# Transposing MLP activations and query numerators by DMA through DRAM instead of on TensorE, in an attention and FFN layer on eight cores

## Chip, cores, metric

One Trainium2 chip, eight NeuronCores, one launch. The metric is device time in microseconds of the slowest core, as the median of several runs. A profile is one more execution, taken by the hardware profiler and read on its slowest core.

## What is computed

One layer on `x` of shape (4, 4096, 1024), in float32, cut to what matters:

```python
def attn(h):                       # h = layernorm(x)
    q = softmax((h @ Wq.T + bq) @ Wfq.T + bfq, axis=-1)   # over all 1024 features
    k = softmax((h @ Wk.T + bk) @ Wfk.T + bfk, axis=-1)
    v = h @ Wv.T + bv
    scores = q_h @ k_h.T           # 16 heads of 64
    return (scores / scores.sum(-1, keepdims=True)) @ v_h
def bitlinear(a, w):               # a rounded to 8 bits per row, w to -1, 0, 1
    return act_quant(a) @ weight_quant(w).T
x = x + attn(layernorm(x))
y = layernorm(x)
x = x + bitlinear(silu(bitlinear(y, w_gate)) * bitlinear(y, w_up), w_down)   # 1024 -> 4096 -> 1024
```

`act_quant` scales each row by 127 over its largest magnitude and rounds; `weight_quant` divides by the mean magnitude of the whole matrix, rounds and clips. There is no softmax over keys, so attention needs only the sum over keys of k times v per head.

## The kernel before

Each core takes half of the rows of one of the four sequences as queries: 16 tiles of 128 rows (`TQ`). For keys it goes over all 32 tiles (`TKV`). Every engine has its own list of instructions, written out by the Python program in the order in which that engine runs them (`pe`, `dv`, `ac`, `gp`, `sp`, L217 to L230); tokens (`at(...)`) become waits on semaphores. So an instruction that waits holds up all that stands behind it on its engine. All DMAs are issued by SP.

**Start.** Products of weight pairs (L421, L401) are formed and weights cast.

**Attention slots**, one for each key tile i (loop at L495 on TensorE, L837 on VectorE, L1075 on ScalarE). TensorE transposes the normalised input (`pe_xt`, L437), forms the V product, the K product and the running sum of k times v (`pe_kv`, L455). In slots 16 to 26 it also forms the query logits of one own tile (`pe_q`, L477). The query side goes on so: VectorE adds the bias and takes the maximum (`dv_tq`, L759), ScalarE takes exp, which gives the numerators `eq` (`ac_eq`, L1066), TensorE transposes them in eight blocks of 128x128 (`pe_qt`, L446), VectorE copies them out of PSUM (`dv_qte`, L738), and SP stores them to DRAM as `s_eqT` (`store_eq`, L642), from where they come back as `eld` when the FFN needs them (`load_eld`, L657). The numerators need not be normalised: the context product has a column that sums them. Five query tiles (`DEFER`) are left to the last slot and the transition (`late_q`).

**Weights.** The FFN weights come in units of 1 MB (`unit_load`, L304). A first pass sums magnitudes on ScalarE (`unit_ac`, L319), for the mean; a second loads each unit again, scales and rounds it on POOL (`unit_gp`, L311) and takes the sign as fp8 on ScalarE. Gate and up weights are finished in the attention slots. The last 24 units (the second half of the down weights' first pass and their second pass) run in FFN tiles 0 to 3 through three buffers: a unit's load waits until the unit three before it is done. `ffn_units` (L372) says which tile has how many: 8, 5, 5, 6.

**Transition** (L516 to L565): the sum of k times v is copied to SBUF (`kvs_evac`), the context product of tile 0 (`pe_ctx`, L517) is formed, the second layer norm follows (`dv_ln2`, `ac_aq`), and the late query tiles are worked off between.

**FFN tiles** (loop at L582). A tile has eight chunks `oc`, each with a gate and an up product of eight matmuls (`pe_half`, L572). ScalarE takes silu of the gate (L1105), VectorE multiplies it by the up product (`dv_h`, L990) and keeps maxima. Then the row's scale is known (`dv_hscale`) and ScalarE writes the rounded activations `hq16` (`ac_hq`, L1123). These have to be transposed for the down product: TensorE does that in the next tile, in four groups of eight blocks after chunks 0 to 3 (`pe_ht`, L538), through one PSUM bank, from which ScalarE copies each group and takes off the rounding constant (`ac_hqt`, L1116). The down product (`pe_down`, L548, two halves of 32 matmuls) of a tile runs three tiles later (`LAG`). The context products of the next tile stand after chunks 1 to 3, its layer norm after chunk 4, its transpose `pe_at` (L529) between the two down halves. After tile 15 three down products are left; ahead of the last one stand its four transpose groups.

```python
            if t >= 1 and oc < 4:
                pe_ht(t - 1, oc)
            if t + 1 < TQ and 1 <= oc <= 3:
                free = at("cm", t + 1, oc - 2) if oc > 1 else at("cm", t, 2)
                pe_ctx(t + 1, oc - 1, KB[0], free)
        if t >= LAG:
            pe_down(t - LAG, 0)
        if t + 1 < TQ:
            pe_at(t + 1)
        if t >= LAG:
            pe_down(t - LAG, 1)
```

Of the kernel before, what the change touches and what calls it, by code (L numbers as in the profile page):

```python
# [92 lines left out]
def build_nc():  # L93
# [16 lines left out]
    s_eqT = nc.dram_tensor("s_eqT", [NQ, D], BF16, kind="Internal")  # L110
# [30 lines left out]
    nm = sb("nm", 4, F32, rSM + 1664)  # L141
# [87 lines left out]
    def sp(sem, out, in_, after=(), done=None):  # L229
        P.put("sync", lambda e: e.dma_start(out, in_), after, done, sem)  # L230

# [140 lines left out]
    ffn_units = {0: list(range(NA, NA + 8))}  # L372
    for t in range(3):
        a, b = NA + 8 + 16 * t // 3, NA + 8 + 16 * (t + 1) // 3
        ffn_units[t + 1] = list(range(a, b))
# [18 lines left out]
    def item(key, lhs, rhs, after, done, freed):  # L394
        b = item_no[0] % 2
# [50 lines left out]
    def pe_qt(t):  # L446
        for c in range(CH):
            pe(lambda e, c=c: e.transpose(
                Tb[:, c * 128:(c + 1) * 128], eq[:, c * 128:(c + 1) * 128],
                identb[...]),  # L450
               [at("EQ", t), t_free[0]] if c == 0 else (),
               ("QT", t) if c == CH - 1 else None)
        t_free[0] = at("QE", t)

# [22 lines left out]
    def pe_q(t):  # L477
        item(("Q", t), x_lhs(TQ + t), w_rhs(wcq), [at("CQe", 7)], ("Q", t),
             at("TQ", t))
# [15 lines left out]
    for i in range(TKV):  # L495
        pe_v(i)
        if i - 1 in slot_q:
            pe_qt(slot_q[i - 1])
# [15 lines left out]
    pe_qt(late_q[0])  # L514
# [23 lines left out]
    def pe_ht(t, g):  # L538
        for c in range(CH):
            cc = g * CH + c  # L540
            pe(lambda e, c=c, cc=cc: e.transpose(  # L541
                Th[:, c * 128:(c + 1) * 128],
                hq16[:, cc * 128:cc * 128 + 128], identh[...]),
               [at("hq", t, g), t_free[0]] if c == 0 else (),
               ("HT", t, g) if c == CH - 1 else None)
        t_free[0] = at("hqT", t, g)

    def pe_down(t, h):  # L548
        for c in range(32):
# [32 lines left out]
    for t in range(TQ):  # L582
# [3 lines left out]
        for oc in range(8):  # L586
# [5 lines left out]
            if t == 0 and oc < 2:  # L592
                pe_qt(late_q[3 + oc])
# [625 lines left out]
```

How the kernel before makes its waits and increments, by code:

```python
    def run(self, eng, e, sems):  # L74
        seen = {}
        for fn, after, sem, by in self.lists[eng]:
            need = {}
            for tok in after:
                assert tok.val is not None, tok.name
                if tok.val > seen.get(tok.sem, 0):
                    need[tok.sem] = max(need.get(tok.sem, 0), tok.val)
            seen.update(need)
            need = list(need.items())
            for s, v in need[:-1]:
                e.wait_ge(sems[s], v)
            inst = fn(e)
            if need:
                inst.wait_op(sems[need[-1][0]], need[-1][1], "sem-ge")
            if sem:
                inst.then_inc(sems[sem], by)
```

## Time and profile before

| | us |
|---|---|
| median of 3 runs (lowest, highest) | 1185.11 (1181.89, 1185.34) |
| the profiled execution | 1180.03 |
| its span on the slowest core, core 4 | 1178.5 |
| spans of the eight cores | 1172.5 to 1178.5 |

The span runs from the first to the last instruction of the core; the execution's time has 1.5 us around it. Busy time is the sum over instructions; matmuls are pipelined, so a single one's duration is longer than its distance from the next. L-numbers are lines of the kernel. An entry such as "L575 PE MATMUL ps<-wg,aqT" names line, engine, operation, output and inputs; in brackets stands the engine's idle time before it and what ended it.

### The profile page before, as it was taken

How to read it: one execution, taken by the hardware profiler on the slowest of the kernel's cores; microseconds unless marked ns; L12 is line 12 of the kernel's file. 1: busy time of each engine (PE TensorE's matmuls, PEld its weight loads, DVE VectorE, ACT ScalarE, POOL GpSimd, SP SyncE). 2: the span in 40 equal slices, each digit the busy share in tenths (PEclk: the TensorE clock that was granted, in tenths of full speed). 3: DMA queues.
4: the chain of work that ended last, by engine and by line, in shares of the span. 5: the costliest groups of instructions: out<-in, count | busy, mean ns of one | idle time of the engine just before them, and what ended most of it. 6: DMA issues, size and time to landing. Idle time of an engine off the chain costs nothing.

```text
span 1178.5 us, 14678 instructions; the slowest of 8 cores (1172.5 to 1178.5 us)
## 1 busy us (share of the span) xinstructions
PE 1107.9 (94%) x6054; PEld 537.7 (46%) x6054; DVE 632.4 (54%) x1156; ACT 556.5 (47%) x668; POOL 133.1 (11%) x68
## 2 busy tenths in 40 slices
PE   6758999999999988978999999999999999999997
PEld 2324445555545433434444444444444444444443
DVE  3266555667777566566744644644644644644310
ACT  2236775777877735756723423423423423423301
POOL 0000000044343500423200000000000000000000
PEclk9979999999999989899999999999999999999998
DMA  8979998789998838633311011011011011000000
GB/s 278 277 227 345 334 339 283 245 278 322 331 331 276 262 105 258 226 119 130 107 45 45 1 45 45 1 45 45 1 46 45 1 45 46 1 18 18 1 37 36
DMA packets 39731, 166.17 MB, mean 141 GB/s; under 512 B 4464, under 2 KB 4464, under 8 KB 31472
## 3 DMA queue, kind: packets, MB, share of 16 engines
q1 hardware_dynamic: 39664, 165.24, 42.5%
q8 instruction: 47, 0.77, 0.3%
q14 instruction: 20, 0.16, 0.0%
HBM read 152.64 MB, written 12.58 MB: 140 GB/s over the span
## 4 chain that ended last, share of the span: by engine, by line
PE 77%; DMA 8%; DVE 7%; ACT 4%; issue 2%; SPq 1%; POOL 1%; DVEq 0%; ACTq 0%; POOLq 0%
PE ps L575 34%; PE ps L551 19%; PE ps L401 19%; PE ps L541 2%; DMA wst<-wgT 2%; DMA stage<-wfkT 2%; DMA bvb<-bv 2%; SPq L230 1%; PE ps L459 1%; DMA wst<-wdT 1%; PE ps L439 1%; DMA wst<-wuT 1%; DMA xr<-x_own 1%; DVE hmid L993 1%; ACT wst L324 1%
## 5 line engine op out<-in xcount | busy, mean ns | idle before, releaser
L575 PE MATMUL ps<-wg,aqT 128*128 128x512 fp8e4 x1024 | 246.6, 385 | 10.8 <-DVE aqT L963 7.3
L575 PE MATMUL ps<-wu,aqT 128*128 128x512 fp8e4 x1024 | 243.6, 381 | 6.4 <-DVE hmid L993 6.4
L1107 ACT ACTIVATE silu<-ps,l 128x512 f32<-128x512 f32 x128 | 87.6, 685 | 229.4 <-PE ps L575 198.8
L993 DVE SCALAR_TENSOR_TENSOR hmid<-ps,l,silu 128x512 f32<-128x512 f32 x128 | 95.9, 749 | 179.8 <-PE ps L575 150.4
L575 PEld LDWEIGHTS ps<-wu,aqT 128*128 128x128 bf16 x1024 | 100.4, 98 | 130.4 <-DVE hmid L993 8.3
L575 PEld LDWEIGHTS ps<-wg,aqT 128*128 128x128 bf16 x1024 | 98.2, 99 | 119.1 <-DVE aqT L963 7.8
L315 POOL TENSOR_SCALAR wst<-wst,msum 128x2048 f32<-128x2048 f32 x48 | 95.3, 1984 | 454.9 <-DMA wst<-wgT 282.3
L401 PE MATMUL ps<-wck,xT 128*128 128x512 bf16 x512 | 119.8, 389 | 17.8 <-DVE xT L735 13.0
L401 PE MATMUL ps<-wv,xT 128*128 128x512 bf16 x512 | 117.4, 383 | 4.5 <-ACT ek L1043 4.5
L985 DVE SCALAR_TENSOR_TENSOR xr<-ps,hsc,xr 128x512 f32<-128x512 f32 x32 | 24.0, 751 | 177.1 <-PE ps L551 177.1
L324 ACT ACTIVATE wst<-wst 128x2048 f32<-128x2048 f32 x48 | 91.2, 1900 | 17.0 <-DMA wst<-wdT 11.5
L1125 ACT ACTIVATE hq<-hmid,hsc 128x1024 f16<-128x1024 f32 x64 | 68.2, 1136 | 55.5 <-DVE hsc L1012 55.5
L401 PEld LDWEIGHTS ps<-wck,xT 128*128 128x128 bf16 x512 | 50.6, 100 | 81.3 <-DVE xT L735 12.3
L551 PE MATMUL ps<-wd,hqTa 128*128 128x512 fp8e4 x384 | 86.9, 387 | 0.0
L1147 POOL TENSOR_TENSOR xr<-xr,bvb 128x1024 f32<-128x1024 f32 x16 | 37.8, 2366 | 414.4 <-DMA xr<-x_own 414.4
L999 DVE TENSOR_REDUCE hmx<-hmid 128x1 f32<-128x1024 f32 x64 | 78.1, 1220 | 2.2
L401 PEld LDWEIGHTS ps<-wv,xT 128*128 128x128 bf16 x512 | 49.1, 99 | 59.1 <-ACT ek L1043 5.0
L551 PE MATMUL ps<-wd,hqTb 128*128 128x512 fp8e4 x320 | 70.5, 380 | 0.0
L747 DVE TENSOR_TENSOR lg<-ps,bkc 128x1024 f32<-128x1024 f32 x32 | 39.2, 1224 | 49.5 <-PE ps L401 45.8
L401 PE MATMUL ps<-wcq,xT 128*128 128x512 bf16 x256 | 60.4, 391 | 0.0
L751 DVE TENSOR_REDUCE nm<-lg 128x1 f32<-128x1024 f32 x48 | 58.6, 1220 | 1.6
L551 PEld LDWEIGHTS ps<-wd,hqTa 128*128 128x128 bf16 x384 | 38.1, 100 | 45.9 <-issue 3.2
(100 smaller groups left out, 1165.5 us busy)
## 6 DMA issues: line engine op xcount, KB each, us to landing
wst<-wgT SPq DMA_DIRECT2D x32, 1024.0 KB, 11.6
wst<-wuT SPq DMA_DIRECT2D x32, 1024.0 KB, 9.5
wst<-wdT SPq DMA_DIRECT2D x32, 1024.0 KB, 8.1
xr<-x_own SPq DMA_DIRECT2D x32, 512.0 KB, 7.0
xr<-x_oth SPq DMA_DIRECT2D x16, 512.0 KB, 12.0
y<-xr SPq DMA_DIRECT2D x16, 512.0 KB, 2.9
stage<-wk SPq DMA_DIRECT2D x8, 512.0 KB, 9.3
stage<-wfkT SPq DMA_DIRECT2D x16, 256.0 KB, 8.4
```

The costliest lines, as they stand in the source:

```text
L315: gp(lambda e: e.tensor_scalar(b, b, msum[:, 4 + w:5 + w], ROUND32, op0=ALU.mult, op1=ALU.add), [at("wld", n), at("scale", w)], ("usc", n))
L324: ac(lambda e: e.activation(b, b, ACTF.Abs, bias=0.0, scale=1.0, accum_out=absc[:, k:k + 1]), [at("wld", n)], ("unit", n))
L401: pe(lambda e, h=h, c=c, l_=l_, r_=r_: e.matmul(AB[b][:, 512 * h:512 * h + 512], l_, r_, start=(c == 0), stop=(c == CH - 1)), (list(after) ...
L551: pe(lambda e, c=c, b=b, o=o: e.matmul(KB[1 + h], b[:, o:o + 128], wd8[:, c * D + 512 * h:c * D + 512 * h + 512], start=(c == 0), stop=(c ...
L575: pe(lambda e, c=c: e.matmul(out, a[:, c * 128:c * 128 + 128], w8[:, c * DI + 512 * oc:c * DI + 512 * oc + 512], start=(c == 0), stop=(c = ...
L747: dv(lambda e: e.tensor_tensor(o, b, bias[...], op=ALU.add), after, done)
L751: dv(lambda e: e.reduce_max(nm[:, col:col + 1], o, axis=AX, negate=True), [at(*done)], done_max)
L993: dv(lambda e: e.scalar_tensor_tensor(hmid[:, 512 * oc:512 * oc + 512], U[oc % 2], l2[:, s + 6:s + 7], sl, op0=ALU.mult, op1=ALU.mult), [a ...
L999: dv(lambda e: e.tensor_reduce(hmx[:, s2 + k:s2 + k + 1], hmid[:, D * k:D * k + D], axis=AX, op=ALU.max, apply_absolute_value=True), [at(" ...
L1107: ac(lambda e: e.activation(silu[:, (oc % 2) * 512:(oc % 2) * 512 + 512], G[oc % 2], ACTF.Silu, bias=0.0, scale=l2[:, s + 5:s + 6]), [at(" ...
L1125: ac(lambda e: e.activation(hq16[:, g * D:(g + 1) * D], hmid[:, g * D:(g + 1) * D], ACTF.Copy, bias=ROUND16, scale=hsc[:, s + 2:s + 3]), [ ...
L1147: gp(lambda e: e.tensor_tensor(xf(t), xf(t), bvb[...], op=ALU.add), [at("x2in", t), at("biases")], ("xb", t))
```

## The change

1. The numerators stay as they are (`eq`, now two buffers). ScalarE itself issues their store to `s_eq`, cut into 128x128 blocks, so that the DRAM side is written in pieces of 256 bytes. `load_eld` becomes a transposing DMA. `pe_qt`, `dv_qte` and `store_eq` are gone.
2. `hq16` is turned to bf16 in place by POOL (`gp_hqs`), stored by SP in two halves to `s_hq` as blocks (`move_hq`) and loaded back by two transposing DMAs (`load_hq`). `pe_ht` and `ac_hqt` are gone.
3. `pe_at` moves to after chunk 6; the context products move to chunks 0 and 1 and use two banks; the second layer norm is spread over chunks 2 to 4 and `ac_aq` to chunk 5.
4. The late queries get logit buffers of their own; their maxima and exps (12 to 15) move into chunks 0 and 1 of FFN tile 0. Gate and up banks wait for one late product each.
5. In tiles 1 to 3 the rounding of the tile before is done at the start of the tile, between its first two silus. The late units are spread 5, 6, 6, 7 and start at chunk 1; SP issues a tile's unit loads three units ahead, and the hq moves of the tile behind them. The mean of the down weights moves to after chunk 3 of tile 1.

The core of the diff:

```diff
     def pe_down(t, h):
-               [at("hqT", t, c // 8), at("unit", len(units) - 1),
-                at("y", t - 1, h) if t else None],
+               [at("hqT", t, c // 16), at("unit", len(units) - 1),
+                at("y", t - 1, h) if t else at("cm", 0, 1 + h)],
...
     for p in range(3):
         pe_ctx(0, p, KB[p], None)
     pe_q(late_q[2])
-    pe_qt(late_q[1])
-    pe_q(late_q[3])
-    pe_qt(late_q[2])
-    pe_q(late_q[4])
+    pe_q(late_q[3], 0)
+    pe_q(late_q[4], 1)
     pe_at(0)
+    gfree = {0: [at("TQ", late_q[3])], 1: [at("TQ", late_q[3])]}
+    ufree = {0: [at("TQ", late_q[4])], 1: [at("TQ", late_q[4])]}
...
+    CB = [KB[0], T, KB[0]]
     for t in range(TQ):
...
-            if t == 0 and oc < 2:
-                pe_qt(late_q[3 + oc])
-            if t >= 1 and oc < 4:
-                pe_ht(t - 1, oc)
-            if t + 1 < TQ and 1 <= oc <= 3:
-                free = at("cm", t + 1, oc - 2) if oc > 1 else at("cm", t, 2)
-                pe_ctx(t + 1, oc - 1, KB[0], free)
+            if t == 1 and oc == 3:
+                mean_pe(2, t_free[0])
+                t_free[0] = at("mean", 2)
+            if t + 1 < TQ and oc == 0:
+                pe_ctx(t + 1, 0, CB[0], at("cm", t, 2))
+                pe_ctx(t + 1, 1, CB[1], t_free[0])
+                t_free[0] = at("cm", t + 1, 1)
+            if t + 1 < TQ and oc == 1:
+                pe_ctx(t + 1, 2, CB[2], at("cm", t + 1, 0))
+            if t + 1 < TQ and oc == 6:
+                pe_at(t + 1)
         if t >= LAG:
             pe_down(t - LAG, 0)
-        if t + 1 < TQ:
-            pe_at(t + 1)
-        if t >= LAG:
             pe_down(t - LAG, 1)
     for t in range(TQ - LAG, TQ):
-        if t == TQ - 1:
-            for g in range(4):
-                pe_ht(t, g)
         pe_down(t, 0)
         pe_down(t, 1)
...
     def load_eld(t):
-        sp(f"dL{t % 2}", eld[t % 2][...], s_eqT.ap()[t * 128:(t + 1) * 128, :],
-           [at("eqs", t), free], ("eld", t))
+        spt(f"dL{t % 2}", eld[t % 2][...], s_eq.ap()[t * D:(t + 1) * D, :],
+            [at("eqs", t), free], ("eld", t))
...
+    def move_hq(t, h):
+        r = s_hq.ap()[(t % 2) * DI + 2048 * h:(t % 2) * DI + 2048 * h + 2048, :]
+        sp(f"dH{h}", r.rearrange("(c n) k -> n c k", n=128),
+           hqs[:, 2048 * h:2048 * h + 2048].rearrange(
+               "p (c k) -> p c k", k=128),
+           [at("hqs", t, 2 * h), at("hqs", t, 2 * h + 1),
+            at("hqT", t - 2, h) if t >= 2 else None], ("hst", t, h))
+
+    def load_hq(t, h):
+        r = s_hq.ap()[(t % 2) * DI + 2048 * h:(t % 2) * DI + 2048 * h + 2048, :]
+        b, o = hqT_at(t, 16 * h)
+        spt(f"dG{h}", b[:, o:o + 2048], r,
+            [at("hst", t, h), at("down", t - 3, 1) if t >= 3 else None,
+             at("Q", TQ - 1), at("EQ", TQ - 1), at("eqs", TQ - 1),
+             at("eqs", TQ - 2)], ("hqT", t, h))
...
     for t in range(TQ):
         if t + 2 < TQ:
             load_eld(t + 2)
         for n in ffn_units.get(t, []):
-            if n >= NA + NWF:
-                unit_load(n)
+            if n + NWF < len(units):
+                unit_load(n + NWF)
+        for h in range(2):
+            move_hq(t, h)
+        for h in range(2):
+            load_hq(t, h)
         if t >= LAG:
             store_y(t - LAG)
...
     def ac_eq(t):
-        k = t % 2 if t in late_q else 1
+        k = t % 2
         ac(lambda e: e.activation(
-            eq[...], lg[:, k * D:(k + 1) * D], ACTF.Exp,
-            bias=nm[:, 2 + t % 2:3 + t % 2], scale=1.0),
-           [at("MQ", t), at("QT", t - 1) if t else None], ("EQ", t))
+            eq[:, k * D:(k + 1) * D], lq_at[t][0], ACTF.Exp,
+            bias=nm[:, 2 + t % 6:3 + t % 6], scale=1.0),
+           [at("MQ", t), at("eqs", t - 2) if t >= 2 else at("CQ", 8)],
+           ("EQ", t))
+        acd(f"dE{k}", s_eq.ap()[t * D:(t + 1) * D, :].rearrange(
+            "(c n) k -> n c k", n=128),
+            eq[:, k * D:(k + 1) * D].rearrange("p (c k) -> p c k", k=128),
+            [at("EQ", t)], ("eqs", t))
...
     for t in range(TQ):
         us = ffn_units.get(t, [])
+        early = 0 < t <= LAG
         for oc in range(8):
-            ac_silu(t, oc)
-            if t >= 1 and oc < 4:
-                ac_hqt(t - 1, oc)
-            if t + 1 < TQ and oc == 6:
+            if early and oc < 2:
+                ac_hq(t - 1, 2 * oc)
+                if oc == 0:
+                    ac_hq(t - 1, 1)
+                    ac_silu(t, 0)
+                else:
+                    ac_silu(t, 1)
+                    ac_hq(t - 1, 3)
+            else:
+                ac_silu(t, oc)
+            if t == 0 and oc == 1:
+                for q in late_q[1:]:
+                    ac_eq(q)
+            if t + 1 < TQ and oc == 5:
                 ac_aq(t + 1)
-            for n in us[oc:oc + 1]:
-                unit_ac(n)
-        for g in range(4):
-            ac_hq(t, g)
-    for g in range(4):
-        ac_hqt(TQ - 1, g)
+            if oc and us[oc - 1:oc]:
+                unit_ac(us[oc - 1])
+        if t >= LAG:
+            for g in range(4):
+                ac_hq(t, g)
...
+    def gp_hqs(t, g):
+        gp(lambda e: e.tensor_scalar(
+            hqs[:, g * D:(g + 1) * D], hq16[:, g * D:(g + 1) * D],
+            -ROUND16, None, op0=ALU.add), [at("hq", t, g)], ("hqs", t, g))
...
     for t in range(TQ):
+        if t:
+            for g in range(4):
+                gp_hqs(t - 1, g)
         if t + 2 < TQ:
             gp_xb(t + 2)
```

`spt` is `sp` with `transpose=True`; `acd` is a plain DMA issued from ScalarE's queue. VectorE's list follows the same order as TensorE's and ScalarE's: `dv_ln2` is cut into three parts for chunks 2, 3 and 4, and `dv_aqt` follows at chunk 6.

## Rows read from the trace of the kernel before

**Rows 1.** The page, busy time of each engine over the span.

```profile
PE 1107.9 (94%) x6054; PEld 537.7 (46%) x6054; DVE 632.4 (54%) x1156; ACT 556.5 (47%) x668; POOL 133.1 (11%) x68
```

**Rows 2.** Stretches: length, busy us of PE, PEld, DVE, ACT, POOL, clock, DMA.

```profile
290.00:345.00 55.00, 54.35 (x334) 27.73 (x333) 41.46 (x53) 43.07 (x49) 19.97 (x11) 1.00 1.00 331
640.00:684.00 44.00, 44.00 (x241) 21.39 (x240) 22.85 (x50) 15.00 (x17) 2.35 (x1) 1.00 0.08 31
1152.00:1178.00 26.00, 19.41 (x99) 9.06 (x96) 2.37 (x4) 4.09 (x4) 0.00 (x0) 0.85 0.10 41
```

**Rows 3.** Timeline of TensorE, one late FFN tile: start, us, what.

```profile
772.53 1.89 PE L575 MATMUL ps<-wg,aqT 128*128 128x512 fp8e4 x8
...
775.99 0.61 PE L541 MATMUL ps<-identh,hq 128*128 128x128 f16 x8
776.43 1.89 PE L575 MATMUL ps<-wg,aqT 128*128 128x512 fp8e4 x8
...
816.67 1.68 PE L575 MATMUL ps<-wg,aqT 128*128 128x512 fp8e4 x7
```

**Rows 4.** Timeline of TensorE, the end.

```profile
1110.89 13.98 PE L551 MATMUL ps<-wd,hqTa 128*128 128x512 fp8e4 x64
...
1152.33 0.61 PE L541 MATMUL ps<-identh,hq 128*128 128x128 f16 x8
...
1158.35 16.40 PE L551 MATMUL ps<-wd,hqTa 128*128 128x512 fp8e4 x64
```

**Rows 5.** Timeline of ScalarE, the rounding of the last tile.

```profile
1113.78 4.26 ACT L1125 ACTIVATE hq<-hmid,hsc 128x1024 f16<-128x1024 f32 x4 [3.67 <-DVE hsc L1012]
```

**Rows 6.** Timeline of TensorE, the transpose group of an attention slot.

```profile
252.42 0.61 PE L448 MATMUL ps<-identb,eq 128*128 128x128 bf16 x8
```

**Rows 7.** Timeline of TensorE, the transition.

```profile
414.05 6.14 PE L401 MATMUL ps<-wcq,xT 128*128 128x512 bf16 x16
...
432.41 1.90 PE L575 MATMUL ps<-wg,aqT 128*128 128x512 fp8e4 x8 [1.54 <-DVE aqT L963]
```

**Rows 8.** Timeline of TensorE, one wait in tile 0 and the starts of tiles 1 to 4.

```profile
460.17 3.54 PE L575 MATMUL ps<-wg,aqT 128*128 128x512 fp8e4 x8 [3.50 <-ACT silu L1107]
...
474.73 3.58 PE L575 MATMUL ps<-wg,aqT 128*128 128x512 fp8e4 x8
...
514.35 3.27 PE L575 MATMUL ps<-wg,aqT 128*128 128x512 fp8e4 x8 [2.89 <-DVE aqT L963]
...
550.87 1.90 PE L575 MATMUL ps<-wg,aqT 128*128 128x512 fp8e4 x8 [2.89 <-DVE aqT L963]
...
596.00 1.89 PE L575 MATMUL ps<-wg,aqT 128*128 128x512 fp8e4 x8
```

**Rows 9.** Timeline of ScalarE, exp, table load and a weight unit in tile 0.

```profile
436.52 1.15 ACT L1068 ACTIVATE eq<-lg,nm 128x1024 bf16<-128x1024 f32 x1 [7.32 <-PE ps L448]
437.69 1.28 ACT L1107 ACT_TABLE_LOAD   x1
...
439.57 1.90 ACT L324 ACTIVATE wst<-wst 128x2048 f32<-128x2048 f32 x1
```

**Rows 10.** DMA issues of the whole span: count, KB each, median us to landing.

```profile
xr<-x_oth SPq DMA_DIRECT2D x16, 512.0 KB, 12.0
...
bvb<-bv SPq DMA_DIRECT2D x1, 512.0 KB, 18.6
```

**Rows 11.** DMA issues from 596 to 1000 us, a quiet queue.

```profile
y<-xr SPq DMA_DIRECT2D x10, 512.0 KB, 2.9
xr<-x_own SPq DMA_DIRECT2D x10, 512.0 KB, 3.2
eld<-s_eqT SPq DMA_DIRECT2D x10, 256.0 KB, 3.5
```

**Rows 12.** The page, POOL's group of the second pass: busy us, mean ns.

```profile
L315 POOL TENSOR_SCALAR wst<-wst,msum 128x2048 f32<-128x2048 f32 x48 | 95.3, 1984 | 454.9 <-DMA wst<-wgT 282.3
```

**Rows 13.** SP's issues of the numerator stores: min, median, max ns.

```profile
L230 SPq DMA_DIRECT2D s_eqT<-eqT x16: 319/338/695, 262.5 to 445.1; - x16
```

More of the change, by code:

```diff
@@ L230, in sp, with spt, acd @@
         P.put("sync", lambda e: e.dma_start(out, in_), after, done, sem)
+    def spt(sem, out, in_, after=(), done=None):
+        P.put("sync", lambda e: e.dma_start(out, in_, transpose=True), after,
+              done, sem)
+    def acd(sem, out, in_, after=(), done=None):
+        P.put("scalar", lambda e: e.dma_start(out, in_), after, done, sem)
     chunks = []
@@ L392, in build_nc, with item @@
     item_bank = {}
-    def item(key, lhs, rhs, after, done, freed):
-        b = item_no[0] % 2
+    def item(key, lhs, rhs, after, done, freed, bank=None):
+        b = item_no[0] % 2 if bank is None else bank
         item_no[0] += 1
@@ L536, in pe_at @@
         t_free[0] = at("aqT", t)
[L538 to L546, printed above, removed]
     def pe_down(t, h):
@@ L1021, in build_nc @@
             if t == 0 and oc < 2:
[L1022 to L1026 removed]
+                dv_mq(late_q[1 + 2 * oc])
+                dv_mq(late_q[2 + 2 * oc])
+            if t == 1 and oc == 3:
+                mean_dv1(2)
+                mean_dv2(2)
+            if t + 1 < TQ:
+                if oc == 0:
+                    dv_ctx(t + 1, 0, CB[0])
+                    dv_ctx(t + 1, 1, CB[1])
+                if oc == 1:
+                    dv_ctx(t + 1, 2, CB[2])
+                if oc == 2:
+                    dv_ln2a(t + 1)
+                if oc == 3:
+                    dv_ln2b(t + 1)
+                if oc == 4:
+                    dv_ln2c(t + 1)
+                if oc == 6:
+                    dv_aqt(t + 1)
         dv_hscale(t)
@@ L1101, in build_nc @@
     ac_aq(0)
-    for t in late_q[2:]:
-        ac_eq(t)
     def ac_silu(t, oc):
@@ L1111, in ac_silu @@
             at("h", t, oc - 2) if oc >= 2 else
-            at("h", t - 1, oc + 6) if t else
-            (at("QT", TQ - 1) if oc else None)],
+            at("h", t - 1, oc + 6) if t else at("Q", late_q[2])],
            ("silu", t, oc))
-    def ac_hqt(t, g):
-        b, o = hqT_at(t, 8 * g)
-        ac(lambda e: e.activation(
-            b[:, o:o + D], Th, ACTF.Copy, bias=-ROUND16, scale=1.0),
-           [at("HT", t, g), at("eqs", TQ - 1), at("eqs", TQ - 2),
-            at("down", t - 3, 1) if t >= 3 else None], ("hqT", t, g))
     def ac_hq(t, g):
@@ L1160, in build_nc @@
             unit_gp(n)
+    for g in range(4):
+        gp_hqs(TQ - 1, g)
     names = sorted(P.count)
```

137 lines of the change are left out of this document (53 added, 84 removed).

## The prediction

> **What bounds the kernel now.** I read the busy times first: TensorE is busy 94% of the span, no other engine over 54% [rows 1]. Then the engines by stretch: in a whole late FFN tile TensorE fills 44.00 of 44.00 us at clock 1.00 while the DMA engines show a share of 0.08; in the attention slots TensorE is also nearly full (54.35 of 55.00), but the DMA share is 1.00 at 331 GB/s [rows 2]. So late tiles have one bound, attention slots have two. Then TensorE's timeline, to see what a transpose costs there. The reader should look at starts, not at the 0.61 us beside them, since matmuls overlap: a group of eight starts at 775.99 and the next work at 776.43, so it takes 0.44 us; one tile runs from 772.53 to 816.67, 44.14 us [rows 3]. Last the two places where TensorE is not full: the end, with its gaps and slow clock [rows 4], and the stretch from the last query products to FFN tile 4 [rows 7, 8].
>
> **Late tiles (4 to 15).** The change takes four groups of eight activation transposes from each: 12 x 4 x 0.44 = 21.1 us [rows 3], all on the path, as nothing else in the tile waits. ACT loses four copies out of PSUM a tile, which were off the path. What is added lies beside: four POOL subtractions of 128x1024, about 1.0 us each as half of the 128x2048 row [rows 12], two stores and two transposing loads of 512 KB. They have three tiles, some 125 us, before the down product needs them. SP waits in order for these subtractions and stores; behind them stand the result store, the next input load and the next numerator load, each needed a tile later. The aq transpose moves before the last gate and up pair; its normalisation is spread over ScalarE's and VectorE's spare time. If that cover fails, TensorE waits at that transpose: see tiles 1 to 3.
>
> **The end.** The last down product now waits for four transposes done one copy at a time: 1152.33 to 1158.35, 6.0 us, and it then runs 16.40 us where an undisturbed one takes 13.98; the granted clock averages 0.85 there, so TensorE ran part of it at 1.2 GHz instead of 2.4 [rows 2, 4]. After the change it follows the others: 6.0 + 2.4 = 8.4 us. The cover: TensorE has three down products, 41.4 us [rows 4], and from the start of hq (2.9 us after the last up product, 4.26 us long [rows 5]) the path needs 7.2 + 1 POOL + 5.8 store + 7 load = 21 us by the prices below.
>
> **Attention.** Eleven slots lose one query transpose group: 11 x 0.44 = 4.8 us [rows 3, 6], VectorE eleven copies, and SP the numerator stores that it had to wait for. But ACT gets their issue, 0.34 us each if as on SP [rows 13], behind its own exp, and stores in pieces of 256 B where each row was 2 KB, in slots where the DMA is full [rows 2]. Bounds: all 4.8 gained, or 5 lost. I take half, 2.4, because both bounds are touched there.
>
> **Transition.** From the query product after the first context product (414.05) to the first gate product (432.41) there are 18.4 us [rows 7]. Removed are two transpose groups (0.9), TensorE's wait for an exp and a VectorE addition ahead of the aqT copy; the first product is still slow (6.14 us where 16 matmuls take 2 x 1.73 [rows 3]), because the wait before it stays. In its place: 0.4 later through ACT's issue, 6.0 + 3.5 + 3.5 for three products, 0.4 transpose, 1.4 copy = 15.2. Gain 3.2.
>
> **Tiles 0 to 3.** They took 42.3, 39.6, 36.5 and 45.1 us between gate starts, 163.6 in all [rows 7, 8]. Without waits a tile is 16 x 1.73 = 27.7 for gate and up, 0.4 for the aq transpose and 0.5 for the context products, which is what the 44.14 leave beside these, the four groups and 13.8 of down products: 28.6 [rows 3, 4]; tile 3 with its down products 42.4. But two waits are built in.
> In tile 0, ACT does four exps (1.15 each; the ones left over) after the second silu, with a table load of 1.28 on either side, since silu needs one after exp [rows 9]. The third exp reuses a buffer and waits for the store of the first. Counting from the first gate start: silu two ends at 6.2, table 7.5, exp 8.7, issue 9.1, exp 10.3; the last two wait for their store (taken as 3.5, the eld row, 256 KB [rows 11]) and for VectorE's maxima, which stand behind the first h and ctx steps, until about 13; they end at 15.4, then issue 0.4, abs 2.0, table 1.3, silu 0.6: 19.7. TensorE wants that silu at 14.5: 5.2 us of wait, and a slow restart, as after the earlier wait of 3.50 us (3.54 where 1.89 is usual [rows 8]): 1.8. Tile 0: 35.6.
> In tiles 1 to 3 the weight unit that ACT needs at chunk 4 is loaded by SP behind the new hq moves. From the tile's start: hq begins at 2.9 and, with two silus between, ends at 8.3; POOL 9.3; store; issues 0.8; then the unit queues behind the second transposing load and the next numerator load (call this T), lands 4.8 later (3.2 for 512 KB [rows 11] and 1.6 for 512 KB more at 331 GB/s [rows 2]), POOL 2.0, ACT 2.0 [rows 9, 12], silu 0.6, aq 1.15. The store: between 2.9 (the y row) and 12.0 (x_oth, in a full queue) [rows 10, 11]; nearest is y, but pieces are short, so twice that, 5.8. T has no row. Below: 0.75 MB at 331 GB/s, 2.4. Above: two loads as slow as bvb, 18.6 + 9.3 = 28 [rows 10]. I take 4.8, twice the lower end, for that load is nearest the eld row. Then aq is ready at 31.3 where TensorE asks at 24.6: 6.7 of wait and some 2.5 of slow clock (474.73: 3.58 [rows 8]). Tiles 1 and 2: 37.8 each (tile 1 has 1.9 of it in the moved mean). Tile 3: the last unit comes one load, POOL and ACT step after, at 38.7, then 13.8 of down products: 52.5. Sum 35.6 + 37.8 + 37.8 + 52.5 = 163.7: nothing gained. Best end: store 2.9, T 2.4 gives 142.7, gain 21. Worst inside this case: store 12.0, T 10 and the numerator stores slow, 40 lost.
>
> **Sum.** 21.1 + 8.4 + 2.4 + 3.2 + 0 = 35.1 us. The profiled execution took 1180.0 (span 1178.5 and 1.5 around it), so 1144.9 for it. The median of the runs, 1185.1, stands 5.1 above it; the forecast for the median is 1185.1 - 35.1 = 1150.
>
> **A rule against the change.** The rows here price a TensorE transpose at 0.44 / 8 = 0.055 us, and no row shows a transposing DMA. The Trainium skill, VectorE: DVE Perf Modes, section The three transpose paths, gives 0.390 us for a 128x128 block on TensorE and 1.309 us by DMA; the first figure is not what this trace shows for pipelined blocks. By the second, as an estimate, 40 blocks a tile would hold the queue 52 us, more than the tile, and the time would be near 1350. Advanced Engine Details and Errata in the Trainium skill, section X-Bar Transpose (TRN2), says instead that such DMAs are about as fast as plain ones, which leaves the sum as it stands.
>
> **Rivals.**
> A. *The units wait longer.* The hq moves hold SP and the queue longer: T of 8 to 15. Tiles 1 to 3 each lose 3 to 10 us more, 1160 to 1182. For it: ACT and SP work in order, and three tiles each have such a wait. Against: the quiet queue lands 512 KB in about 3 us [rows 11]. Chance 0.20.
> B. *The transposing loads become the bound* (slower than before). Place: SP's queue. With the bvb row's 18.6 us for 512 KB [rows 10], T is 28, tiles 1 to 3 lose 3 x 23 = 70, giving 1220; and a late tile's loads, 2 x 18.6 + 9.3 = 46.5, exceed its 42.4, another 12 x 4.1 = 49, giving 1270. It decides from T = 4.8 + 35.1 / 3 = 16.5, where the whole gain is gone. For it: nothing in the trace shows these loads. Against: bvb was in a full queue. Chance 0.13; centre 1245. The 1.309 us of the Trainium skill, quoted above from its section The three transpose paths, belong to this case.
> C. *The early tiles run free.* At the best end of the bounds the gain is 35 + 21, time 1129, and with all of attention 1126. Chance 0.07.
> That TensorE still does these transposes is excluded: both helpers are gone and nothing else writes those tiles.
>
> **How the numbers follow.** Forecast case, 1132 to 1160: 0.60. A change of 0.3%, 3.6 us, is about what can be told from none. Range 1126 to 1182: forecast, A and part of C, just over 0.8; B lies outside. Faster: 0.60 + 0.18 + 0.07 = 0.85. Same: 0.02, from A's end. Slower: 0.13.
>
> **What would show it.** Right: the page has no PE group with hq or eq; a late tile repeats in 42.4 us with TensorE full; the end has no gap before the last 64 down products; waits of 5 us stand before a gate product in tile 0 and before the aq transposes in tiles 0 to 2, released by ACT. Wrong: late tiles over 44 us, a TensorE wait for a DMA of hqT, unit loads landing 25 us or more into the early tiles (A, B), or waits of TensorE in the attention slots.

## The result and the profile after

The changed kernel took 1172.45 us (median of five runs, 1169.79 to 1173.63) where the kernel before took 1182.42 on the same chip: ratio 0.9908, 95% interval 0.9881 to 0.9934. The prediction was 1150, with a range of 1126 to 1182. The direction was right and the time lies inside the range; the gain was 10 us where 35.1 were forecast. A few executions on record ran with a lower granted clock on one half of the cores and took about 5 to 6% longer; no number here is from one of them.

Three marks on each core's TensorE timeline cut the span into stages: the second product of the weight means (at about 242 us, in the attention phase; called the first mean product in what was expected of the runs), the first gate product of tile 0, and the first down product (end of tile 3). Their means over the eight cores, worked out from the eight timelines of each profiled execution:

```
us, mean of 8 cores       to mean   mean        first gate  first down  end,   end,
                          product   to first    to first    to the      mean   slowest
                                    gate        down        end                core
before                    242.4     189.2       148.2       595.5       1175.4  1178.5
after                     242.1     188.9       164.9       568.0       1163.8  1171.0
```

So 27.5 us were gained in the late tiles and the end, 0.3 in the attention phase and the transition, and 16.7 were lost in tiles 0 to 3. In these two executions the slowest core stood 3.1 us above the mean before and 7.2 after. That is not the change's doing: over 25 other executions of the kernel before the slowest core stood 2.5 to 11.1 us above the mean (median 6.9), over the five of the changed kernel 3.9 to 7.5. So the mean over the cores says more of a stage than the slowest core does.

The late tiles and the end first. The windows of TensorE for one late tile (length, busy us of PE, PEld, DVE, ACT, POOL, clock, DMA share, GB/s), and TensorE's timeline at the end:

```profile
618.25:660.60 42.35, 42.35 (x210) 19.69 (x208) 24.16 (x50) 10.80 (x13) 11.74 (x5) 1.00 0.33 75
```

```profile
1111.85 13.98 PE L539 MATMUL ps<-wd,hqTa 128*128 128x512 fp8e4 x64
...
1153.29 13.98 PE L539 MATMUL ps<-wd,hqTa 128*128 128x512 fp8e4 x64
```

A tile now repeats in 42.35 us with TensorE full, against the 44.14 of [rows 3], and the last down product takes 13.98 us behind the others with no gap, where [rows 4] show a gap and 16.40. On the slowest cores tiles 4 to 15 took 493.6 us (618.25 to 1111.85) where they had taken 514.9 (596.00 to 1110.89 [rows 4, 8]), 21.3 less, and the rest of the span 59.2 where it had been 67.6, 8.5 less. The price is on the DMA engines, 0.33 of a late tile against 0.08 [rows 2], where it costs nothing. The page shows why, and what the copies on GpSimd really take (busy us, mean ns of one, then the idle time before them):

```profile
PE 1080.8 (92%) x5414; PEld 503.7 (43%) x5414; DVE 622.0 (53%) x1140; ACT 494.2 (42%) x606; POOL 309.9 (26%) x132
...
DMA packets 201262, 199.65 MB, mean 170 GB/s; under 512 B 170096, under 2 KB 170096, under 8 KB 193008
...
L1164 POOL TENSOR_SCALAR hqs<-hq 128x1024 bf16<-128x1024 f16 x64 | 177.1, 2768 | 290.7 <-ACT hq L1126 286.9
```

GpSimd is busy 26%, not 11% [rows 1], and one of its copies of hq takes 2.77 us where the prediction had 1.0. Of 201262 packets 170096 are shorter than 512 B.

Now tiles 0 to 3: TensorE's timeline, the tile starts and the waits in them (start, us, what, and in brackets the idle time before it and who ended it).

```profile
437.48 1.90 PE L559 MATMUL ps<-wg,aqT 128*128 128x512 fp8e4 x8 [0.79 <-DVE aqT L965]
...
457.66 3.59 PE L559 MATMUL ps<-wg,aqT 128*128 128x512 fp8e4 x8 [5.16 <-ACT silu L1116]
...
474.27 1.89 PE L559 MATMUL ps<-wg,aqT 128*128 128x512 fp8e4 x8
...
492.29 0.38 PE L357 MATMUL ps<-msum,ones 128*128 128x1 f32 x2 [3.58 <-DVE msum L352]
...
511.84 1.03 PE L529 MATMUL ps<-identh,aq 128*128 128x128 f16 x8 [7.09 <-ACT aq L958]
...
540.82 3.59 PE L559 MATMUL ps<-wg,aqT 128*128 128x512 fp8e4 x8 [8.09 <-ACT silu L1116]
...
582.93 3.59 PE L559 MATMUL ps<-wg,aqT 128*128 128x512 fp8e4 x8 [8.09 <-ACT silu L1116]
...
603.13 15.28 PE L539 MATMUL ps<-wd,hqTa 128*128 128x512 fp8e4 x64 [2.92 <-ACT wd L347]
...
618.25 1.89 PE L559 MATMUL ps<-wg,aqT 128*128 128x512 fp8e4 x8
```

The waits of 5.16 in tile 0 and 7.09 in tile 1 were forecast (5.2 and 6.7; that the second size came out is luck, as told below). The two of 8.09 in tiles 2 and 3 were not: TensorE waits there for a silu, so ScalarE is stuck earlier in the tile than the prediction had it. ScalarE's timeline shows on what, and GpSimd's why:

```profile
508.17 2.00 ACT L347 ACTIVATE wd<-wst,cst 128x2048 fp8e4<-128x2048 f32 x1 [11.84 <-POOL wst L325]
...
538.19 2.00 ACT L347 ACTIVATE wd<-wst,cst 128x2048 fp8e4<-128x2048 f32 x1 [11.54 <-POOL wst L325]
```

```profile
478.40 11.32 POOL L1164 TENSOR_SCALAR hqs<-hq 128x1024 bf16<-128x1024 f16 x4 [58.38 <-ACT hq L1126]
...
506.16 1.97 POOL L325 TENSOR_SCALAR wst<-wst,msum 128x2048 f32<-128x2048 f32 x1 [13.71 <-DMA wst<-wdT]
...
522.47 11.31 POOL L1164 TENSOR_SCALAR hqs<-hq 128x1024 bf16<-128x1024 f16 x4 [9.04 <-ACT hq L1126]
533.86 2.34 POOL L1160 TENSOR_TENSOR xr<-xr,bvb 128x1024 f32<-128x1024 f32 x1
536.18 5.87 POOL L325 TENSOR_SCALAR wst<-wst,msum 128x2048 f32<-128x2048 f32 x3
```

In tile 1 the unit's transfer is late: GpSimd itself idles 13.71 us for it. In tile 2 the transfers are there (no idle time before the three scalings at 536.18), but four copies and a bias addition, 13.7 us, stand ahead of them. SyncE's timeline has the reason for tile 1:

```profile
484.04 6.08 SPq L233 DMA_DIRECT2D s_hq<-hqs  x2
490.34 6.38 SPq L236 DMA_TRANSPOSE hqTa<-s_hq  x2
...
498.08 18.46 SPq L233 DMA_DIRECT2D wst<-wdT  x6
```

SyncE has to wait for GpSimd's copies first, and then the two transposing loads alone keep it for 6.38 us (3.86 and 1.83 for their issue, 0.7 for the second store's landing) where the prediction had 0.8 for two issues. The unit load leaves only at 498.08, 23.8 us after the tile's start, where the working had 15.9. From its issue to GpSimd's scaling it then took 8.1 us, less than the 9.6 (T and 4.8) of the working: the issue was late, not the transfer.

Last the attention phase: of the chain that ended last, the steps on the numerator stores and the transition (start, us, what), and ScalarE's largest wait between 235 and 430 us (us in total, times, longest).

```profile
279.05 23.99 DMA s_eq<-eq
...
315.65 32.59 DMA s_eq<-eq
...
397.68 2.17 SPq L236
399.90 11.04 DMA xr<-x_own
411.08 2.36 POOL xr L1160
413.44 1.96 POOL wst L325
```

```profile
ACT eq L1075 <- DMA s_eq<-eq: 17.5, 4, 9.7
```

A store of 256 KB takes up to 32.59 us to land, and ScalarE waits for its buffer. In the transition GpSimd's addition to an input row, which waits for that row's transfer, stands ahead of the last weight unit of the attention phase; ScalarE casts that unit before it copies the KV sums, and TensorE waits for those. The kernel before has the same order, at a lower price. GpSimd's and TensorE's timelines before, then TensorE's after:

```profile
402.49 2.35 POOL L1147 TENSOR_TENSOR xr<-xr,bvb 128x1024 f32<-128x1024 f32 x1 [9.35 <-DMA xr<-x_own]
```

```profile
411.82 0.62 PE L448 MATMUL ps<-identb,eq 128*128 128x128 bf16 x8 [2.36 <-ACT eq L1068]
413.20 1.05 PE L520 MATMUL ps<-kvs,eld 128*128 128x130 bf16 x8 [0.77 <-ACT kvs L1093]
```

```profile
422.37 1.05 PE L518 MATMUL ps<-kvs,eld 128*128 128x130 bf16 x8 [7.65 <-ACT kvs L1105]
```

Before, the numerator load kept SyncE 0.47 us and not 2.17, GpSimd idled 9.35 us for the row and not 12.84, and TensorE waited 2.36 us for an exp and then 0.77 for the sums. Now it waits 7.65 us for the sums on this core, 6.4 in the mean, where it was 0.7. Cut at this first context product, the stretch from mean product to gate product lost 5.5 us ahead of it (168.8 to 174.3) and gained 5.9 behind it (20.5 to 14.6), in the mean of the cores.

### The profile page after: what moved, and what is told of

Its sections match the earlier page's. It is cut to its first block, busy times and chain, and to the rows that moved or that the text cites. A ratio compares the mean times of both kernels' runs of the same rounds, so it can differ in the third digit from the quotient of the medians.

```text
span 1171.0 us, 13476 instructions; the slowest of 8 cores (1154.8 to 1171.0 us)
## 1 busy us (share of the span) xinstructions
PE 1080.8 (92%) x5414; PEld 503.7 (43%) x5414; DVE 622.0 (53%) x1140; ACT 494.2 (42%) x606; POOL 309.9 (26%) x132
## 2 busy tenths in 40 slices
DMA packets 201262, 199.65 MB, mean 170 GB/s; under 512 B 170096, under 2 KB 170096, under 8 KB 193008
## 4 chain that ended last, share of the span: by engine, by line
PE 67%; DMA 14%; ACT 7%; DVE 5%; POOL 4%; issue 2%; SPq 1%; ACTq 0%; DVEq 0%; POOLq 0%
PE ps L559 31%; PE ps L539 19%; PE ps L411 15%; DMA s_eq<-eq 5%; DMA wst<-wdT 2%; POOL hqs L1164 2%; DMA stage<-wfkT 2%; DMA wst<-wgT 2%; DMA bvb<-bv 2%; POOL wst L325 1%; DVE nm L739 1%; DMA xr<-x_own 1%; SPq L233 1%; ACT wg L347 1%; ACT eq L1075 1%
## 5 line engine op out<-in xcount | busy, mean ns | idle before, releaser
L559 PE MATMUL ps<-wg,aqT 128*128 128x512 fp8e4 x1024 | 249.8, 388 | 22.3 <-ACT silu L1116 21.3
L1164 POOL TENSOR_SCALAR hqs<-hq 128x1024 bf16<-128x1024 f16 x64 | 177.1, 2768 | 290.7 <-ACT hq L1126 286.9
L411 PE MATMUL ps<-wck,xT 128*128 128x512 bf16 x512 | 123.5, 397 | 21.6 <-ACT vst L1066 12.8
L411 PEld LDWEIGHTS ps<-wck,xT 128*128 128x128 bf16 x512 | 51.2, 102 | 89.0 <-ACT vst L1066 16.7
L1160 POOL TENSOR_TENSOR xr<-xr,bvb 128x1024 f32<-128x1024 f32 x16 | 37.8, 2366 | 156.0 <-DMA xr<-x_own 155.8
L411 PEld LDWEIGHTS ps<-wv,xT 128*128 128x128 bf16 x512 | 49.2, 99 | 58.7 <-ACT ek L1050 4.6
```

Of the source, the lines that this page charges most:

```text
L411: pe(lambda e, h=h, c=c, l_=l_, r_=r_: e.matmul(AB[b][:, 512 * h:512 * h + 512], l_, r_, start=(c == 0), stop=(c == CH - 1)), (list(after) ...
L559: pe(lambda e, c=c: e.matmul(out, a[:, c * 128:c * 128 + 128], w8[:, c * DI + 512 * oc:c * DI + 512 * oc + 512], start=(c == 0), stop=(c = ...
L1160: gp(lambda e: e.tensor_tensor(xf(t), xf(t), bvb[...], op=ALU.add), [at("x2in", t), at("biases")], ("xb", t))
L1164: gp(lambda e: e.tensor_scalar(hqs[:, g * D:(g + 1) * D], hq16[:, g * D:(g + 1) * D], -ROUND16, None, op0=ALU.add), [at("hq", t, g)], ("hq ...
```

## Experiments

**The attention phase: are the stores late, and why?** Three kernels. The first stores each numerator row whole, 2048 B, and leaves out the blocks that the load back needs, so that the numerators come back permuted and that part of the layer is not computed:

```diff
-            "(c n) k -> n c k", n=128),
-            eq[:, k * D:(k + 1) * D].rearrange("p (c k) -> p c k", k=128),
+            "(n c) k -> n (c k)", n=128),
+            eq[:, k * D:(k + 1) * D],
```

> The numerators are stored as plain rows of 2 KB (8 pieces for each DMA engine) instead of 256 B pieces (64), from the same queue; the DRAM layout is then not the one that the transposing load wants, so the numerators come back permuted: that part of the result is not computed. Theory A (each short piece waits its turn behind a long row of SP's queue, 64 turns): stores land in under 12 us even in the attention slots, ScalarE waits for none, the first gate product comes some 8 us earlier on the slowest core, about 1162 us in place of 1172. Rival A' (the DMA engines are full there, so any store on them lands late): stores still land after 20 us and more, 1170 to 1174.

The second gives the stores a third buffer:

```diff
-    eq = sb("eq", 2 * D, BF16, rXT + 12288)
+    eq = sb("eq", 3 * D, BF16, rXT + 10240)
...
-        k = t % 2
+        k = t % 3 if t < 12 else 1 + t % 2
+        last = t - 3 if t < 12 else t - 2
...
-           [at("MQ", t), at("eqs", t - 2) if t >= 2 else at("CQ", 8)],
+           [at("MQ", t), at("eqs", last) if last >= 0 else at("CQ", 8)],
```

> A third numerator buffer: the exp of a slot waits for the store of three slots before instead of two. Theory A: the stores land as late as now (20 to 33 us), but ScalarE hardly waits for them, because three slots are 34 us; the slots shorten by 6 to 9 us on the slowest core, 1163 to 1166 us. Rival A' (the slots are held by full DMA engines through weight units and inputs as well): the waits move to other DMAs, 1170 to 1174.

The third keeps the pieces of 256 B and issues them from SyncE, in the queue of the long rows:

```diff
-        acd(f"dE{k}", s_eq.ap()[t * D:(t + 1) * D, :].rearrange(
...
+    def store_eq(t):
+        k = t % 2
+        sp(f"dE{k}", s_eq.ap()[t * D:(t + 1) * D, :].rearrange(
...
+        if i - 1 in slot_q:
+            store_eq(slot_q[i - 1])
```

> One edit: the stores of the query numerators, still in pieces of 256 B, are issued by SyncE into the queue of the long rows and not by ScalarE into a queue of their own. Theory A (the pieces are late because a second queue gets its turn packet by packet beside the long rows; in the one queue a store is a single entry and its pieces pass together): the longest landing in the attention phase falls from 24 to 33 us to under 15 us, ScalarE waits for no store, first mean product to first gate product falls from 188.9 us to 182 to 185, time 1167 to 1170 us. Rival (the pieces themselves are slow, whichever queue holds them, and now the weight units behind them are late as well): landings over 20 us stay, ScalarE or GpSimd waits longer, that stretch is 189 or more and the time 1172 to 1180 us.

Measured: 1169.29 (ratio to before on the same chip 0.9876, 0.9855 to 0.9897), 1169.27 (0.9878, 0.9858 to 0.9899) and 1164.26 us (0.9847, 0.9815 to 0.9879); the changed kernel's ratio was 0.9908. The first two times miss what was expected of theory A (1162, and 1163 to 1166) and would not decide against its rival; the stretch and the landings do. From mean product to first gate product the three take 182.4, 185.7 and 182.4 us in the mean, against 188.9, and four kernels below that leave this phase as it is take 187.8 to 188.9. In tiles 0 to 3 they lose 1.5, 4.0 and 1.5 us again; why is not tested. The tile view of the numerators in DRAM holds the 16 stores and the 16 loads back together; its landings (min, median, max) on the slowest core, whole rows in the second queue, then pieces in SyncE's queue:

```profile
DMA to landing us min/median/max: 2.0/5.8/10.8
```

```profile
DMA to landing us min/median/max: 2.7/5.1/12.5
```

Of the stores alone, over all cores, the longest landing is 10.3 us in the first and 12.6 in the third, and ScalarE waits for a store in neither. In the second the landings stay long, up to 35.6 us, but the third buffer covers them on seven cores; on the eighth ScalarE waits 4.6 us. So the late stores cost 6.5 us of this phase. Two remedies give it back, longer pieces in the second queue and the same pieces in the queue of the long rows: the stores were late where both came together, pieces of 256 B and a queue of their own beside long rows. That each piece waits for its turn there, as theory A has it, is argued; no row here shows the turns.

The third buffer gives back half. For the other half the trace names a place: on seven cores ScalarE's issue of one or two stores took 0.70 to 5.19 us where 0.38 is usual, 2.4 us in the mean of the cores, of the 3.3 that are missing. The tile view on core 7 (min, median, max ns); what held the issue is not tested:

```profile
L240 ACTq DMA_DIRECT2D s_eq<-eq x16: 378/378/5192, 244.0 to 445.6; - x16
```

**Tiles 0 to 3: GpSimd's copies or SyncE's moves?** Each was tried alone, then both. First the copies of hq on VectorE:

```diff
-            for g in range(4):
-                gp_hqs(t - 1, g)
...
+    def dv_hqs(t, g):
+        dv(lambda e: e.tensor_scalar(
...
+            if t and oc == 1:
+                for g in range(3):
+                    dv_hqs(t - 1, g)
```

> The subtraction that makes hqs goes from POOL to VectorE (after chunks 1 and 2). Theory B (POOL's 2.77 us for each of four holds both the hq moves and, in POOL's order, the scaling of the weight units): the waits of 8.1 us before a gate product in tiles 2 and 3 vanish, tile 1 loses some of its 7 us, 15 to 22 us gained, 1150 to 1157. Rival B' (SP's transposing loads, about 3 us of issue each, hold the unit loads): the unit at chunk 4 still comes late, a wait of 5 us or more stays in each of tiles 1 to 3, gain at most 10, 1162 or more.

Second, three unit scalings ahead of the copies, still on GpSimd:

```diff
+        for n in us[:3]:
+            unit_gp(n)
         if t:
             for g in range(4):
                 gp_hqs(t - 1, g)
...
-        for n in ffn_units.get(t, []):
+        for n in us[3:]:
```

> POOL's order in tiles 1 to 3 changed: the first three weight units, then the four hqs, then the rest. Theory B: the 8.1 us waits at the third silu of tiles 2 and 3 vanish, but the hq moves and with them SP's next unit loads come up to 8 us later, so that the wait before the aq transpose grows by 4 to 8 in tiles 2 and 3: 1166 to 1172. Rival B' (the unit loads behind SP's moves alone set the time): each of tiles 2 and 3 grows by what the moves are late, 1174 to 1180.

Measured: 1172.64 us (0.9912, 0.9877 to 0.9947) and 1178.61 (0.9961, 0.9946 to 0.9976). From first gate to first down product they take 165.7 and 175.3 us against 164.9: the first gains nothing where theory B expected 15 to 22, the second loses ten. In the first, GpSimd has lost its copies and idles for transfers, which SyncE issues behind the moves of hq (GpSimd's timeline, SyncE's, and ScalarE's largest wait from 430 to 610 us):

```profile
544.83 1.97 POOL L325 TENSOR_SCALAR wst<-wst,msum 128x2048 f32<-128x2048 f32 x1 [23.61 <-DMA wst<-wdT]
```

```profile
529.59 6.84 SPq L236 DMA_TRANSPOSE hqTb<-s_hq  x2
...
538.26 16.93 SPq L233 DMA_DIRECT2D wst<-wdT  x6
```

```profile
ACT wd L347 <- POOL wst L325: 47.1, 3, 18.3
```

So GpSimd's copies alone do not explain the loss. In the second they move behind three units, and the two waits of 8.09 are gone; but the stores, the transposing loads and, on SyncE behind those, the next units come later too. ScalarE waits 57.0 us for units in this stretch where it waited 45.9, and TensorE 19.35 and 16.99 us before the aq transposes of tiles 2 and 3. Third, SyncE's order alone:

```diff
+        for n in ahead[:3]:
+            unit_load(n)
+        if t:
+            for h in range(2):
+                move_hq(t - 1, h)
+            for h in range(2):
+                load_hq(t - 1, h)
+        for n in ahead[3:]:
+            unit_load(n)
```

> One edit, on SyncE's queue: in tiles 1 to 3 the first three weight-unit loads are issued ahead of the previous tile's half stores and transposing loads of the query numerators' successor hq, which in the changed kernel stand in front of them. GpSimd still makes the four 2.77 us copies of hq ahead of its unit scalings. Measured from the first gate product to the first down product (mean over the cores: 148.2 us before, 164.9 in the changed kernel, 165.7 with the copies on VectorE). Theory S (the units are late because their loads are issued late): 150 to 158 us, time 1159 to 1166 us. Rival P (GpSimd's copies hold the scalings, the loads would have been in time): 163 to 167, time 1170 to 1174. Mixed (tile 1 held by SyncE, tiles 2 and 3 by GpSimd): 157 to 162, time 1165 to 1170.

Fourth, this and the copies on VectorE together:

> Both edits together: hq copied on VectorE (0.42 us each there) and the first three unit loads of a tile ahead of the stores and transposing loads on SyncE. Each alone leaves the other's queue in front of the units. Theory S+P (two queues in series, both must be cleared): first gate to first down product 145 to 153 us, time 1155 to 1161 us. If SyncE alone was the cause: the same as the kernel with SyncE's order alone, within 2 us. If neither was (ScalarE's own work, or the transfers' speed, holds the casts): 160 to 167, time 1168 to 1174.

Measured: SyncE's order alone 1169.60 us (0.9881, 0.9861 to 0.9902), with 164.8 us from gate to down product, no gain in this stretch; both together 1151.79 (0.9731, 0.9706 to 0.9755), below the 1155 to 1161 expected, with 147.9 us, 17.0 less than the changed kernel and level with before. With SyncE's order alone the transfers arrive and GpSimd stands in the way. TensorE's wait for aq in tile 1 is gone, but 8.09 and 6.41 us before a gate product stay in tiles 2 and 3, and the wait for the last cast, whose unit is still loaded behind the moves, grew from 2.92 to 14.95 on the slowest cores. GpSimd's timeline, then TensorE's:

```profile
509.31 11.31 POOL L1172 TENSOR_SCALAR hqs<-hq 128x1024 bf16<-128x1024 f16 x4 [12.68 <-ACT hq L1134]
520.70 2.34 POOL L1168 TENSOR_TENSOR xr<-xr,bvb 128x1024 f32<-128x1024 f32 x1
523.02 5.87 POOL L325 TENSOR_SCALAR wst<-wst,msum 128x2048 f32<-128x2048 f32 x3
```

```profile
601.37 16.05 PE L539 MATMUL ps<-wd,hqTa 128*128 128x512 fp8e4 x64 [14.95 <-ACT wd L347]
```

With both, SyncE's timeline has the unit loads first, the copies are cheap (the tile view of hqs: min, median, max ns), and ScalarE's wait for units between 430 and 610 us is down from 45.9 to 13.6:

```profile
479.06 5.56 SPq L233 DMA_DIRECT2D wst<-wdT  x3
484.67 6.90 SPq L233 DMA_DIRECT2D s_hq<-hqs  x2
493.51 6.73 SPq L236 DMA_TRANSPOSE hqTa<-s_hq  x2
500.29 5.18 SPq L233 DMA_DIRECT2D wst<-wdT  x3
```

```profile
L1025 DVE TENSOR_SCALAR hqs<-hq x64: 411/416/2114, 479.8 to 1105.8; 128x1024 bf16<-128x1024 f16 x64
```

```profile
ACT wd L347 <- POOL wst L325: 13.6, 4, 9.0
```

TensorE's largest wait left there is 11.84 us, for the last cast. Theory S and its rival P both fall as the only cause: each queue hides the other, and either cure alone measures nothing in this stretch. Theory S+P holds.

**The transition.** One move on GpSimd's queue:

```diff
         for n in slot_units[i]:
             unit_gp(n)
-        if i == TKV - 2:
-            gp_xb(0)
+    gp_xb(0)
     gp_xb(1)
```

> One edit on GpSimd: the first of the additions of the bias to the late x rows, which waits for a transfer, moves from in front of the last attention-phase weight unit to behind it. Theory T (the transition's new wait: GpSimd stands idle for that row's transfer, the unit is late, ScalarE's copies of the KV sums stand behind the unit): TensorE's wait for these copies falls from a mean of 6.4 us over the cores (3.0 to 7.7) to 0.4 to 2, the first gate product comes 4 to 6 us earlier against the first mean product, and the time falls to 1166 to 1169 us. Rival (ScalarE's last exponential and its store, which the moved query products make late, hold the copies): the wait stays over 5 us and the time at 1171 to 1174.

Measured: 1168.01 us (0.9863, 0.9839 to 0.9886); mean to first gate product 185.1, that is 3.8 less; TensorE's wait for the KV sums 2.6 us on every core instead of 4.0 to 7.7. Both fall a little short of what was expected (4 to 6 less, a wait of 0.4 to 2). GpSimd's timeline, then TensorE's:

```profile
402.69 1.97 POOL L325 TENSOR_SCALAR wst<-wst,msum 128x2048 f32<-128x2048 f32 x1 [3.47 <-DMA wst<-wuT]
413.03 6.96 POOL L1160 TENSOR_TENSOR xr<-xr,bvb 128x1024 f32<-128x1024 f32 x3 [8.36 <-DMA xr<-x_own]
```

```profile
418.31 0.78 PE L518 MATMUL ps<-kvs,eld 128*128 128x130 bf16 x8 [2.64 <-ACT kvs L1105]
```

The unit is scaled 8 us before the row lands. Theory T holds for the larger part of the wait; what is left of the wait is the exponential, held by VectorE's maximum and followed by the store's issue, ahead of the copies on ScalarE.

**All of it together.** Whole rows in DRAM in their right order (TensorE reads its weights with a stride instead), the addition behind the last unit, copies on VectorE, unit loads first:

```diff
-                eld[t % 2][:, pr * 128:pr * 128 + 128],
+                eld[t % 2][...].rearrange(
+                    "k (n c) -> k n c", c=NPAIR)[:, :, pr],
```

> All edits that the theories name: numerators stored as rows of 2048 B and read back with a stride in TensorE's weight loads; the bias addition behind the last unit; hq copied on VectorE; three unit loads ahead of the moves on SyncE. If the terms add (attention 3, transition 5, tiles 13 us below the changed kernel's 1172): 1149 to 1154 us. If the gains hide one another or a next wait takes over half: 1157 to 1163. If the strided weight loads cost PE time (128 of them, 0.1 us each when hidden), the tiles with context products lose up to 5 us of this.

Measured: 1143.97 us (1143.23 to 1145.11; 0.9663, 0.9644 to 0.9682), below the lower expectation. The stages are 178.6, 148.5 and 569.1 us: the attention terms add up (10.3 less than the changed kernel; 6.5 and 3.8 apart), and so does that of tiles 0 to 3 (16.4). The strided weight loads are slower, but hidden: a late tile repeats in 42.37 us. The tile view of eld:

```profile
L518 PEld LDWEIGHTS ps<-kvs,eld x128: 142/145/172, 407.3 to 1020.4; 128*128 128x128 bf16 x128
```

The changed kernel has 95/98/152 there. TensorE's largest wait left in tiles 0 to 3 is 9.4 us for the last cast. One more kernel issues all unit loads ahead of the moves:

```diff
-        for n in ahead[:3]:
+        for n in ahead:
...
-        for n in ahead[3:]:
-            unit_load(n)
```

> The kernel with all edits, and in it all unit loads of a tile, not the first three alone, issued ahead of the stores and transposing loads. In that kernel TensorE waits 9.4 us for the last cast before the first down product, and SyncE issues the last unit's load at 562 us, behind the two stores and two transposing loads of tile 2. If that order holds the last cast: the wait falls to 0 to 4 us, first gate to first down product 138 to 145 us (148.5 before), time 1136 to 1141 us. If ScalarE's own work or the slots hold it: 147 to 150 us, time 1143 to 1145. If the moves now come too late for the next tile's copies: slower, 1146 or more.

Measured: 1141.54 us (1141.24 to 1142.32; 0.9657, 0.9630 to 0.9683), a ratio that cannot be told from that of the last kernel. The stretch stays at 148.4 us, not the 138 to 145 expected if SyncE's order set it. The wait for the last cast fell to 2.5 us on the slowest core, and TensorE waits elsewhere, for a VectorE step of the context (7.25 us, and 5.92 a tile later); on ScalarE the rounding of hq now waits for the store that moved back (waits of 430 to 610 us: in total, times, longest):

```profile
509.18 0.44 PE L518 MATMUL ps<-kvs,eld 128*128 128x130 bf16 x2 [7.25 <-DVE tmp L894]
```

```profile
ACT hq L1144 <- DMA s_hq<-hqs: 18.7, 3, 9.4
```

So SyncE's order did hold the last cast, but that wait was not the bound: waits earlier in the stretch take its place. That the later rounding brings them about is not shown.

## Why the prediction was right, and where it failed

**Late tiles and end: right.** 29.5 us were forecast and 27.5 came in the mean of the cores, with a tile of 42.35 us against 42.4; on the slowest cores the two terms of 21.1 and 8.4 came as 21.3 and 8.5. The copies were mispriced even here, 2.77 for 1.0, and it cost nothing: the three tiles of cover were enough.

**Attention, "I take half, 2.4": failed.** The prediction saw that pieces of 256 B go into a full queue and put the worst at 5 us lost, but then took half of the gain, with no row for what a store there takes to land (its 3.5 stands for the stores of tile 0, which did land in at most 3.1). The stores of this phase landed after up to 32.59 us, and late stores took 6.5 us of the phase, by the runs with whole rows and with one queue. Without them, and without the transition's wait, the stretch to the first gate product gains 10.6 us (189.2 to 178.6), more than the 2.4 + 3.2 forecast; with them it gained 0.3.

**Transition, "Gain 3.2": failed.** The working after the wait held: the three query products to the first gate product took 14.3 us (423.21, where the first of them starts, to 437.48), against 14.8 (the 15.2 without the 0.4 of ACT's issue). What it missed is the wait in front: "0.4 later through ACT's issue" left GpSimd's queue out, where an addition that waits for a row stands ahead of the last unit. The order is that of the kernel before, but the row is loaded behind the numerator load on SyncE, whose issue now took 2.17 us. The wait cost 3.8 us by the run that moves the addition.

**Tiles 0 to 3, "nothing gained": failed, and the largest miss, 16.7 us.** On the slowest core the four tiles took 36.8, 44.0, 41.3 and 58.7 us where 35.6, 37.8, 37.8 and 52.5 were worked out. The wait of tile 0 came as worked out. The size of tile 1's came by luck: aq was ready 37.6 us after the tile's start, not 31.3, and TensorE asked for it at 30.5, not 24.6, since it had waited 3.58 us for the mean and restarted slowly; the two errors cancel. The same wait, forecast for tile 2, was 2.25 us there. Two terms were mis-sized: "POOL 9.3" (all four copies done 15.4 us after the start of tile 1, at 489.72) and "issues 0.8" (6.38 for the two transposing loads), so GpSimd could scale tile 1's unit from 31.9 us after the tile's start, where the working had it landed at 25.5. And one wait was not in the sum: in tiles 2 and 3 the units had landed, but their scalings stood on GpSimd behind the copies and a bias addition, 13.7 us, so that ScalarE was stuck ahead of a silu and not only of aq. The prediction counted the copy as a step in the path of its own data, never as work queued ahead of the unit. With both queues cleared the stretch takes 147.9 us, level with the 148.2 before, which is the zero that was forecast, though by another way.

**The rivals.** A, units that wait longer, is where the time fell (1160 to 1182), but not by the T of 8 to 15 that it put there: from the 8.1 us between issue and scaling T was at most 3.3. The moves hold SyncE by their issue, behind GpSimd's copies; and they would have cost as much by themselves, for with the copies on VectorE the stretch still took 165.7 us. B did not happen: a transposing load of 512 KB landed in 4.2 to 5.9 us in the median of each buffer, 7.2 at most, not in 18.6, and the late tiles are full. The rule weighed against the change does not hold here either: by the 1.309 us a block of the Trainium skill's VectorE: DVE Perf Modes, section The three transpose paths, such a load of 16 blocks would take 20.9 us as an estimate, and this case's trace disagrees with its 4.2 to 5.9.

**The sum.** On the mean of the cores the terms measured are 27.5 + 0.3 - 16.7, and 0.3 at the start: 11.4, close to the 11.6 by which the mean end moved. The medians moved by 10.0. On the slowest core of the two profiled executions 7.5 are left, but how far that core stands from the mean varies from one execution to the next by more than this difference.

## What to carry to other kernels

Where work moves to another engine, list what is already queued there, and cost the new instruction for what stands behind it as well as for its own path; a queue in series with another hides it, so clear both before judging either. Price the issue of a DMA apart from its transfer, and a short-piece transfer by what shares the DMA engines with its queue. When an edit gains nothing, read the idle time of the engine that it relieved: here it named the next queue at once.

## What the runs showed of the hardware

- A store of 256 KB in pieces of 256 B, from a second queue beside one of long rows, landed after up to 32.59 us in the changed kernel; the same pieces in the queue of the long rows after at most 12.6 us, and whole 2048 B rows in the second queue after at most 10.3.
- A transposing load keeps its issuing engine: 1.14 us in the median for 256 KB and 1.8 to 4.0 us for 512 KB, where the plain store of 512 KB took 0.38.
- GpSimd's copy with an addition, 128x1024 from f16 to bf16, took 2768 ns; its f32 pass over twice as many elements takes 1984 [rows 12]. VectorE did the same copy in 416 ns in the median.
- TensorE's weight load with a stride of 16 bytes between elements took 145 ns in the median where the dense one took 98, and was hidden behind the matmuls: a late tile took 42.37 us with it and 42.35 without.
